# Order of a tile's output ops and the next tile's remainders on VectorE in an expert stage

### What does this kernel compute?

```python
probs = softmax(xt @ Wr + br); top_p, top_idx = top_k(probs, 2)
weights = top_p / top_p.sum(-1)
xn = (xt - mu) * rsqrt(var + eps)
xe = xn * ln_g[e] + ln_b[e]
h = gelu(xe @ W1[e] + b1[e])          # 128 -> 512
y = h @ W2[e] + b2[e]                 # 512 -> 128
out = x + (weights * y[top_idx]).sum(1)
```

### What does the change do?

VectorE's slot has three pieces: indices and weights of tile s+1, remainders of tile s+1, and bias and weight of tile s. The change puts the remainders last. No operation, operand or semaphore count differs; the waits travel with their pieces.

```diff
@@ slot_b of VectorE, behind the indices and weights of tile s+1
-                if tile(t):
-                    if since(t, 2):
-                        dve.wait_ge(s_down_ps, t - 1)
-                    for half in range(2):
-                        v = slice(half * HC // 2, (half + 1) * HC // 2)
-                        dve.wait_ge(s_hid_hi, 2 * t + (half + 1))
-                        dve.tensor_tensor(hid_l(q)[:, v, :], hid(q)[:, v, :], hid_h(q)[:, v, :],
-                                          ALU.subtract).then_inc(s_hid_lo, 1)
                 t, q, r = s, k % 2, k % YB
                 if tile(t):
...
                     dve.wait_ge(s_y_sum, t + 1)
                     dve.tensor_tensor(yw[:, r, :, :], yw[:, r, :, :], spread(w_sel[:, k, :], [128, TC, D], 2),
                                       ALU.mult).then_inc(s_yw, 1)
+                t, q = s + 1, (k + 1) % 2
+                if tile(t):
+                    if since(t, 2):
+                        dve.wait_ge(s_down_ps, t - 1)
+                    for half in range(2):
+                        v = slice(half * HC // 2, (half + 1) * HC // 2)
+                        dve.wait_ge(s_hid_hi, 2 * t + (half + 1))
+                        dve.tensor_tensor(hid_l(q)[:, v, :], hid(q)[:, v, :], hid_h(q)[:, v, :],
+                                          ALU.subtract).then_inc(s_hid_lo, 1)
```

### Where does the old version spend its time?

One profiled execution on the slowest core, in us unless ns is written; L12 is line 12 of the kernel. 1 busy time (PEld: TensorE's weight loads), 2 busy tenths in 40 slices (PEclk: granted clock), 3 DMA queues, 4 the chain that ended last, 5 costly groups with the idle time before them and its releaser, 6 DMA issues.

```text
span 854.9 us, 23857 instructions
## 1 busy us (share of the span) xinstructions
PE 678.3 (79%) x6865; PEld 569.0 (67%) x6866; DVE 673.4 (79%) x2429; ACT 553.0 (65%) x1043; POOL 550.7 (64%) x552
## 2 busy tenths in 40 slices
PE   6888888888888886587799999999999999981000
PEld 4665666666666565425699999999999999981000
DVE  5799999999999998785577777777777777770990
ACT  3798787778887886345477777777777777760000
POOL 1016777777777777775777777777777777775000
PEclk9999999999999997598899999999999999995555
DMA  6744111111111111115544444444444444432999
GB/s 174 219 139 141 52 55 52 54 54 55 52 53 55 55 52 55 51 52 124 102 81 97 93 98 96 96 97 97 100 97 97 94 100 97 99 76 90 420 403 278
DMA packets 172247, 92.97 MB, mean 109 GB/s; under 512 B 121208, under 2 KB 160781, under 8 KB 170144
## 3 DMA queue, kind: packets, MB, share of 16 engines
q1 hardware_dynamic: 138656, 49.81, 23.9%
q0 software_dynamic: 16896, 34.12, 12.8%
q10 hardware_dynamic: 16640, 8.39, 3.3%
HBM read 30.74 MB, written 44.73 MB: 88 GB/s over the span
## 4 chain that ended last, share of the span: by engine, by line
issue 26%; DVE 23%; POOL 20%; DMA 10%; ACT 8%; SPq 5%; PE 4%; POOLq 1%; ACTq 0%; DVEq 0%
POOL y_d L491 20%; DMA x<-in_x_dram 6%; ACT arena L565 3%; ACT arena L554 2%; DMA w2h<-y_d 2%; ACT arena L506 2%; DVE st L655 2%; SPq L389 1%; DVE row_out L786 1%; DVE st L846 1%; DVE x L967 1%; DVE x L969 1%; DMA w2l<-y_d 1%; DVE nmx L830 1%; DVE mv L662 1%
## 5 line engine op out<-in xcount | busy, mean ns | idle before, releaser
L491 POOL DMA_INDIRECT y_d<-w_stage,y_idx x272 | 291.9, 1073 | 92.6 <-issue 88.5
L481 POOL DMA_INDIRECT rows_d<-row_out,idx x256 | 252.8, 988 | 99.9 <-issue 78.8
L591 ACT ACTIVATE arena<-ps 128x1024 f32<-128x1024 f32 x136 | 138.8, 1021 | 98.1 <-PE ps L1123 96.9
L1136 PE MATMUL ps<-w2h,arena 128*128 x2176 | 197.6, 221 | 2.1 <-DVE arena L941 2.1
L1136 PE MATMUL ps<-w2l,arena 128*128 x1088 | 192.4, 220 | 0.0
L941 DVE TENSOR_TENSOR arena<-arena 128x1024 f16<-128x1024 f32 x136 | 161.3, 1223 | 22.6 <-ACT arena L595 22.1
L1136 PEld LDWEIGHTS ps<-w2h,arena 128*128 128x128 f16 x2176 | 166.2, 98 | 9.0 <-issue 2.3
L1121 PE MATMUL ps<-w_stage,w1h 128*128 128x256 f16 x544 | 150.6, 277 | 11.0 <-DVE w2l L910 5.0
L1123 PE MATMUL ps<-w_stage,w1l 128*128 128x256 f16 x544 | 150.6, 277 | 0.0
L1122 PE MATMUL ps<-w_stage,w1h 128*128 128x256 f16 x544 | 150.6, 277 | 0.0
L595 ACT CAST arena<-arena 128x1024 f16<-128x1024 f32 x136 | 142.2, 1046 | 8.0
(11 more groups left out here) (184 smaller groups left out, 1201.7 us busy)
## 6 DMA issues: line engine op xcount, KB each, us to landing
x<-in_x_dram SPq DMA_DIRECT2D x16, 512.0 KB
out_dram<-x ACTq DMA_DIRECT2D x16, 512.0 KB, 6.1
y_d<-w_stage,y_idx POOLq DMA_INDIRECT x272
w_stage<-in_L_ffn_W_dram SPq DMA_DIRECT2D x16, 256.0 KB, 5.8
rows_d<-row_out,idx POOLq DMA_INDIRECT x256, 2.3
w1h<-y_d SPq DMA_DIRECT2D x4, 1024.0 KB, 7.5
w1l<-y_d SPq DMA_DIRECT2D x4, 1024.0 KB, 7.7
w2h<-y_d SPq DMA_DIRECT2D x4, 1024.0 KB, 7.9
```

The lines of the kernel that those rows point to most:

```text
L481: pool.indirect_dma_start(rows_d[:, :], bass.IndirectOffsetOnAxis(ap=idx[:, kg, n:n + 1], axis=0), row_out[:, kg, n % GB, :], None).then_i ...
L491: pool.indirect_dma_start(y_d[:, :], bass.IndirectOffsetOnAxis(ap=y_idx[:, k, c:c + 1], axis=0), yw[:, k % YB, c, :], None, bounds_check=P ...
L591: act.activation(hid(q)[:, v, :], ps_up[:, v, :], ACT.Gelu, scale=1.0 / WS).then_inc(s_gelu, 1)
L1136: last = pe.matmul(ps_y(q)[:, n, :], part(q)[:, c, n * 128:(n + 1) * 128], w[:, v], start=c == 0 and m == 0, stop=c == HC - 1 and m == 2)
```

### How fast was the old version?

| what | value |
|---|---|
| time, median of 3 runs | 855.46 us (855.24 to 855.68) |
| profiled execution | 856.88 us |
| its span in the trace | 854.9 us |
| TensorE busy | 678.3 us (79%) |
| VectorE busy | 673.4 us (79%) |
| ScalarE busy | 553.0 us (65%) |
| GpSimd busy | 550.7 us (64%) |

### What was expected?

The prediction took a loop between TensorE and VectorE, 6.8 us a tile, as the bound: 67 tile steps times (6.8 - 5.5) is 87 us, less about 4 at the end, plus some; 855.5 + 88 = 943 us, range 926 to 975.

### What happened to the run time?

Change in run time: +15.5%.

The changed kernel takes 987.95 us (median of 4 runs, 986.2 to 990.98) against 855.57 us: a ratio of 1.1545, 95% interval 1.1523 to 1.1567, or 132 us more. The forecast was 943 us with a range of 926 to 975: right in direction, too small by 45 us.

A forecast was written before the change was run, and what follows sets the result against it.

The forecast's parts named there:

- GpSimd set the pace before: Steady stretch of the kernel before: GpSimd never waits for data, its four scatters of a tile taking 5.49 us.
- closes a loop: Expert stage: down product, bias, weight and next tile's remainders follow one another, 6.8 us a tile against GpSimd's 5.49.
- the up product hides beneath VectorE: TensorE in each tile: the 2.62 us up product fits beneath VectorE's 3.8 us, leaving some 1.2 us idle.
- 3.8 us in a row: VectorE in each tile: bias 0.74, weight 0.69 and remainders 2.36 us, one after another.
- perhaps 2.7 when TensorE has waited: TensorE's down product in each tile: taken as 2.85 us, perhaps 2.7 us after a wait.
- 0.2 us of hand-overs: Passing work between TensorE and VectorE: about 0.2 us a tile, an estimate.
- the upper side: Expert stage: gaps in every tile could bring a granted clock of 0.50, 1.2 GHz, into the whole stage.
- the end of the stage would win about 4 us: End of the stage: GpSimd keeps up, so its lag shrinks by about one tile, an estimated -4 us.
- the loop's turn: An addition to the summed time, set against the -4 us at the end: may add some, no size given.

### Why the prediction had the direction and missed the size

The main cause, shown: VectorE's bias op waits for the down product of tile s, the remainders of tile s+1 now stand behind it in program order, and the down product of tile s+1 waits for them. That loop holds 3.09 us of down product, 0.34 to the bias, 3.75 of bias, weight and remainders and 0.14 back: 7.32 us, the measured step, against 5.40 us before. The parts follow each other, so that they add up to the step is no proof; what shows the loop is that no part holds slack (bias began 0.34 us after the down product's last matmul, before the change 2.1 us after it) and that the step moves with the part taken out. With half of the remainders put back ahead of bias, a step of 6.18 us was expected beforehand, and 6.19 was measured (903.7 us in all, against 988 as changed). With the same wait in the old order, bias and weight behind the remainders, the step was 5.72 us (874.9 us in all). That point is the weaker one: the loop's parts fill it with 5.71 us, but so do TensorE's up and down products, and GpSimd never waited for data.

Point by point:

- That GpSimd set the pace before, with TensorE nearly as full: held. In the changed kernel GpSimd waits 101 us for data in a stretch of 310 us where before it waited for none.
- That the new order closes a loop which GpSimd no longer limits, and that the up product hides beneath VectorE: held. TensorE idles 1.6 us a tile; the forecast said 1.2.
- That bias, weight and remainders take 3.8 us in a row: held, 3.75.
- That the down product takes 2.85 us, "perhaps 2.7 when TensorE has waited", plus 0.2 us of hand-overs: this step failed. Together they are 3.57 us, not 3.05, and 0.52 us in 67 steps are 35 of the 45 us missed. Three parts of it can be read. The 2.85 us ran from the first down matmul to the first up matmul, while VectorE waits for the last down matmul to end, 0.15 us later. A down product released by a wait is slower at its start, not faster: 2.94 us from its first matmul to the first up matmul, where the kernel before had 2.7 to 2.9 us; and with bias and weight done a tile later the 47 down products that ran straight on took 2.84 us at the median to the end of their last matmul, the 19 that had waited 3.09. With the wait filled by other matmuls it stayed 3.09, so the idle time is not the reason; what is stays open. And the hand-overs are 0.34 and 0.14 us. Of the 0.34, about 0.2 belong to the bias piece itself: when the remainders stood right behind the same wait, they began 0.12 us after it. That reading the expert's number from registers is that piece's cost is argued from the code, not shown.
- That the clock could fall because of the gaps was named as the upper side but priced at nothing in the likeliest case. It fell to 0.50 in 8 tiles, whose down product took 4.4 to 4.7 us instead of 3.09, and with the gap filled by matmuls whose result nobody reads the kernel took 975.5 us: 12.5 us for the clock.
- That the end of the stage would win about 4 us because GpSimd no longer lags: held: GpSimd's last scatter ended 11.6 us after the start of the last bias before and 7.2 us after it now, 4.4 us less.

The forecast of 943 with 35 and 12.5 added is 990.5 us, against 988. The forecast's sum also holds some 5 us for "the loop's turn" that no row stood for. So the mechanism was right, the turn of the loop was mis-sized, and the clock was left out of the likeliest time; the range, drawn for the clock on its upper side, left too little room for both.

A first thought for a cure, doing bias and weight a tile later so that VectorE never waits for the running down product, took 893.9 us. It opens the loop, but GpSimd's scatters then meet VectorE's ops in worse places, take 1204 ns in the mean instead of 1073, and pace the stage at 6.13 us a tile. Whether they could be kept apart was not tried.

### What carries over to other kernels?

When an op is moved on an in-order engine, write down what the ops ahead of it wait for: if one of them waits for the consumer's previous turn, the two engines now take turns, and the step is the sum around the loop. Price such a loop from end to end, last matmul's end to the next op's start and back, by rows of tiles that really waited; here a price from rows that had not waited left out half a microsecond of 7.3. On the first of these steps, the Trainium skill, "Perfetto Trace Analysis", section "Optimization Strategy", says to find the semaphore on which the engine waits in a gap and the instruction that updates it; the trace agrees, as TensorE's 108.6 us of waiting name VectorE's remainders and VectorE's 224.3 us name the down product.

### What did the runs show of the hardware?

A scatter of GpSimd that begins while a remainder op of VectorE runs can be held until that op ends. Between 450 and 750 us all scatters with no remainder beside them took 0.98 us in the changed kernel, and the 40 that began inside one 1.15; with bias a tile later the 56 that began inside one took 1.62 in the mean and 1.97 at most. One tile of that kernel by the timeline:

```profile
597.85 0.98 POOL L491 DMA_INDIRECT y_d<-w_stage,y_idx  x1 [0.30 <-issue]
598.34 0.69 DVE L950 TENSOR_TENSOR w_stage<-w_stage,w_sel 128x512 f32<-128x512 f32 x1
598.95 2.35 DVE L959 TENSOR_TENSOR arena<-arena 128x1024 f16<-128x1024 f32 x2
599.14 1.88 POOL L491 DMA_INDIRECT y_d<-w_stage,y_idx  x1 [0.30 <-DVE w_stage L950]
601.33 0.98 POOL L491 DMA_INDIRECT y_d<-w_stage,y_idx  x1 [0.30 <-issue]
```

The second scatter starts inside the first of two remainder ops, which ends at about 600.17 us by its 1.22 us in other tiles, and itself ends 0.85 us after that, at 601.02. The next one starts at 601.33, past both, and takes 0.98. A tile of the changed kernel:

```profile
604.56 2.35 DVE L960 TENSOR_TENSOR arena<-arena 128x1024 f16<-128x1024 f32 x2
...
605.48 1.15 POOL L491 DMA_INDIRECT y_d<-w_stage,y_idx  x1 [2.31 <-DVE w_stage L951]
```

This scatter, too, ends 0.85 us after the first remainder op. The kernel before shows the same beside the weight op, and nothing of it beside bias:

```profile
449.24 0.69 DVE L959 TENSOR_TENSOR w_stage<-w_stage,w_sel 128x512 f32<-128x512 f32 x1
449.71 1.08 POOL L491 DMA_INDIRECT y_d<-w_stage,y_idx  x1 [0.30 <-issue]
...
605.59 0.74 DVE L955 SCALAR_TENSOR_TENSOR w_stage<-b_rep,ps 128x256 f32<-128x256 f32 x2
605.69 0.98 POOL L491 DMA_INDIRECT y_d<-w_stage,y_idx  x1 [0.30 <-issue]
```

The scatter at 449.71 ends 0.86 us after the weight op; the one at 605.69 begins with over 0.6 us of bias to come and takes 0.98. The remainder and weight ops read two tensors in SBUF, bias one there and one in PSUM. The Trainium skill, "SBUF — State Buffer", section "Who interferes with whom", states that a VectorE instruction with two inputs in SBUF contends with a GpSimd instruction that reads SBUF; the trace agrees, with 0.98 us beside bias and up to 1.97 beside remainders.

The clock: in the changed kernel, once the stage ran steadily, every fourth tile had a gap of 1.69 to 1.73 us ahead of its down product, the others at most 1.62. Of the 14 with the longer gap, 8 had a down product of 4.4 us or more, each with a granted clock of 0.50 over 2 us within it; 6 kept 3.05 to 3.09 us. Between them no tile with the shorter gap had a long one. What decides between the 8 and the 6 stays open.
